# Pad rows written after the tables, x kept in DRAM during pass 1, four adjacency slots, one payload for both scatters

**Profile.** How to read it: one execution, slowest core, us unless ns; L and a number is a source line. 1 busy time by engine, 2 the same in 40 slices (tenths; PEclk the granted TensorE clock), 3 DMA queues, 4 the chain that set the end, 5 groups by cost and what they waited for, 6 DMA issues and landing times. The chain is left out here.

```text
span 1328.9 us, 38098 instructions
## 1 busy us (share of the span) xinstructions
PE 1024.4 (77%) x14777; PEld 951.3 (72%) x14777; DVE 1053.9 (79%) x2130; ACT 766.3 (58%) x1374; POOL 422.1 (32%) x421
## 2 busy tenths in 40 slices
PE   4388798878999999984699924799997111999992
PEld 4388798878999998984588823688886111888882
DVE  7498686568778978788788858999997867788885
ACT  3575475646687598562466616767773231666651
POOL 3441010111010004636776622200000577766600
PEclk9999999899999998998899967899999555999996
DMA  6367859987997722661232237789890223232114
GB/s 259 123 238 277 320 199 343 350 330 270 377 339 266 274 79 68 233 231 52 76 98 79 71 111 281 297 336 373 357 369 37 76 88 114 79 91 76 41 33 159
DMA packets 76226, 261.49 MB, mean 197 GB/s; under 512 B 11566, under 2 KB 21852, under 8 KB 55464
## 3 DMA queue, kind: packets, MB, share of 16 engines
q1 hardware_dynamic: 49448, 206.20, 42.8%
q10 hardware_dynamic: 17536, 36.21, 7.4%
q0 software_dynamic: 9088, 16.94, 3.8%
HBM read 204.06 MB, written 57.07 MB: 197 GB/s over the span
## 5 line engine op out<-in xcount | busy, mean ns | idle before, releaser
L1459 PE MATMUL banks<-rowops,m 128*128 128x130 f16 (+1 forms) x8192 | 491.0, 223 | 79.9 <-DVE m L1569 78.2
L1459 PEld LDWEIGHTS banks<-rowops,m 128*128 128x128 fp8e4 x8192 | 483.6, 99 | 86.2 <-DVE m L1569 52.9
L1331 ACT ACTIVATE pos<-f1g,col_steep 128x512 fp8e4<-128x512 f32 x512 | 322.2, 710 | 90.2 <-DVE m L1563 90.2
L1906 PE MATMUL agg<-ry,ah 128*128 128x258 f16 x1024 | 174.1, 276 | 17.4 <-ACT accg L1813 9.7
L1906 PE MATMUL agg<-ry,al 128*128 128x129 f16 x1024 | 173.4, 221 | 0.0
L1807 ACT ACTIVATE ah<-adjg 128x2048 f16<-128x2048 f32 x64 | 122.2, 1916 | 46.8 <-PE agg L1906 46.8
L1846 DVE TENSOR_TENSOR al<-adjg,ah 128x2048 f16<-128x2048 f32 x64 | 144.8, 2320 | 4.3 <-ACT ah L1807 3.4
L772 ACT ACTIVATE h32b<-banksb,b1b 128x256 f32<-128x256 f32 x220 | 92.0, 470 | 58.3 <-PE banksb L870 58.3
L1906 PEld LDWEIGHTS agg<-ry,ah 128*128 128x128 f16 x1024 | 100.4, 98 | 33.3 <-issue 11.3
L1270 POOL TENSOR_TENSOR vd<-xf,col_wd 128x512 f32<-128x512 f32 x16 | 20.8, 1301 | 286.9 <-DVE xf L1617 235.8
L1504 DVE TENSOR_SCALAR fresh<-adj 128x2048 fp8e4<-128x2048 f32 x48 | 63.0, 1312 | 52.0 <-DMA adj<-in_adj 51.9
(11 more groups left out here) (360 smaller groups left out, 1767.2 us busy)
## 6 DMA issues: line engine op xcount, KB each, us to landing
adj<-in_adj SPq DMA_DIRECT2D x96, 1024.0 KB, 5.7
adjg<-in_adj SPq DMA_DIRECT2D x64, 1024.0 KB, 7.4
x_rows<-pad ACTq DMA_DIRECT2D x8, 4420.0 KB, 25.8
adj<-x_rows SPq DMA_DIRECT2D x39, 130.0 KB, 2.1
xgb<-x_rows SPq DMA_DIRECT2D x39, 130.0 KB, 2.2
wfb<-in_L_ffn_W SPq DMA_DIRECT2D x18, 256.0 KB, 3.5
f1g<-f_row SPq DMA_DIRECT2D x16, 256.0 KB, 5.2
fresh<-in_L_ffn_W SPq DMA_DIRECT2D x16, 256.0 KB, 3.1
```

The source lines that it names most:

```text
L1331: ins = nc.scalar.activation(pos[:, n % 2, i, :], f1g[:, kg % 2, :], ACT.Sigmoid, bias=steep[:, jt:jt + 1], scale=STEEP, saturate=False)
L1459: mm = nc.tensor.matmul(sums_of(kg, t, o), m[:, n % RING, j, t * P:(t + 1) * P], operand(k, q, j, o, h), start=first, stop=last, skip_grou ...
L1906: mm = nc.tensor.matmul(bank[t][:, 0:W if part else 2 * W], (ah, al)[part][:, q % RING, jt % CJ, t * P:(t + 1) * P], ry[:, jt, 0, :] if pa ...
```

**Old kernel.**

| what | before |
|---|---|
| measured time, median of 3 runs | 1328.02 us (1327.06 to 1332.36) |
| the profiled execution's own time | 1331.05 us |
| its span in the profile | 1328.9 us |
| TensorE / VectorE / ScalarE / GpSimd busy | 1024.4 / 1053.9 / 766.3 / 422.1 us |
| TensorE's mean granted clock | 0.912 of full speed |
| DMA, mean over the span | 197 GB/s, 261.49 MB |

**Task.**

```python
def _L0_gnn_ref(x, h0, a, temp, adj, l):
    feat_1 = x @ a[:Fdim]
    feat_2 = x @ a[Fdim:]
    e = jax.nn.leaky_relu(feat_1 + feat_2.T, ALPHA)
    U = jax.nn.softmax(jnp.where(adj > 0, e, NEG_INF), axis=1)
    prop_u = U @ x                      # pass 1
    ...                                 # feat from prop_u, x and the row sums
    pu = U @ feat                       # pass 2
    ...
    return out

def _L0_ffn_ref(x, Wg, bg, W1, b1, W2, b2):
    top_w, top_i = jax.lax.top_k(xf @ Wg + bg, 2)
    top_w = jax.nn.softmax(top_w, axis=-1)
    ...
        h = jax.nn.gelu(xf @ W1[e] + b1[e], approximate=False)
        out = out + w_dense[:, e:e + 1] * (h @ W2[e] + b2[e])

def _L1_gnn_ref(x, adj, kernel, bias, beta):
    scale = jnp.reciprocal(jnp.sum(adj, axis=1) + beta)
    agg = adj @ x + beta[:, None] * x
    return scale[:, None] * agg @ kernel + bias

x = x + _L0_gnn_ref(_layernorm(x), L0_gnn_h0, L0_gnn_a, L0_gnn_temp, adj, 1)
x = x + _L0_ffn_ref(_layernorm(x)[None], ...)[0]
x = x + _L1_gnn_ref(_layernorm(x), adj, L1_gnn_kernel, L1_gnn_bias, L1_gnn_beta)
x = x + _L1_ffn_ref(_layernorm(x)[None], ...)[0]   # the same MoE plus a shared expert
```

**Patch.**

- The fills of `x_rows` go. Each expert's region grows by one block (`STRIDE`), and once the last table is known SyncE writes 256 pad rows behind each expert's last row, between the loads of units 8 and 9; one spare block is written early.
- `x` (2 MB) is written to DRAM before pass 1's streaming and loaded back near its end; its place serves as two more adjacency slots.
- A batch keeps one copy of its rows. The payload of the first choice is scattered (8 scatters), then, when these have landed, the payload is rewritten for the second choice and 8 more scatters go. The copy that doubled the rows (`pool_second`) goes.
- The scaled rows for pass 2 are split by ScalarE and VectorE some chunks later (`ROWS_AT`).
- Weights are staged through four buffers in both layers; the first table is computed while TensorE routes the last batch.

```diff
-ROWS = R * N + 8 * UW
+STRIDE = REGION + 1
+ROWS = (R * STRIDE + 1) * UW
...
-        self.stages = 4 if shared else 2
+        self.stages = 4
-        self.xr = [sb(f"xr{k}", [P, n, BT, 2, RW], F16) for k, n in enumerate((1, NB2 - 1))]
+        self.xr = [sb(f"xr{k}", [P, n, BT, RW], F16) for k, n in enumerate((1, NB2 - 1))]
+        self.second = sb("second", [P, 2, BT])
+        self.padded = sb("padded", [P, R], WORD)
...
         if u == FULL:
             after(sp, self.s_in[NB2 - 1], 2 * BT * 16)
             after(sp, self.s_tab, 2)
+            after(sp, self.s_pads, 16 * R)
+            after(sp, self.s_spare, 16)
...
+    def sp_pads(self, sp):
+        nc = self.core.nc
+        after(sp, self.s_tab, 2)
+        for e in range(R):
+            row = nc.values_load_multi_w_load_instructions(
+                self.padded[0:1, e:e + 1], engines=(mybir.EngineType.SP,), min_val=0, max_val=R * STRIDE * UW - UW,
+                skip_runtime_bounds_check_because="the row after an expert's last, within its region")[1][0]
+            rows = self.x_rows[bass.ds(row, UW), :].rearrange("(p t) f -> p t f", t=UT)
+            sp.dma_start(rows, self.core.pad[:, :, :].bitcast(WORD)).then_inc(self.s_pads.sem, 16)
+
+    def sp_units(self, sp):
+        for u in range(UNITS):
+            self.sp_unit(sp, u)
+            if u == XR:
+                self.sp_pads(sp)
...
-    def pool_second(self, pool, i):
-        after(pool, self.s_xl, 2 * i + 2)
-        rows = self.xr_of(i)
-        self.core.G.link(self.core.nc.gpsimd.tensor_copy(rows[:, :, 1, 0:2 * P], rows[:, :, 0, 0:2 * P]))
-
-    def pool_scatter(self, pool, i, j):
+    def pool_scatter(self, pool, i):
+        nc, G = self.core.nc, self.core.G
+        self.pool_ids(i, 0)
+        after(pool, self.s_slot, i + 1)
+        after(pool, self.s_pay, i + 1)
+        after(pool, self.s_xl, 2 * i + 2)
         for k in range(2):
-            nc.gpsimd.indirect_dma_start(self.x_rows, bass.IndirectOffsetOnAxis(self.slot[:, i, k, j:j + 1], 0),
-                                         self.xr_of(i)[:, j, k, :].bitcast(WORD), None).then_inc(self.s_in[i].sem, 16)
+            if k:
+                after(pool, self.s_in[i], BT * 16)
+                self.pool_ids(i, 1)
+                G.link(nc.gpsimd.tensor_copy(self.xr_of(i)[:, :, 2 * P + 2:2 * P + 4].bitcast(F32).squeeze(2), self.second[:, i % 2, :]))
+            for j in range(BT):
+                nc.gpsimd.indirect_dma_start(self.x_rows, bass.IndirectOffsetOnAxis(self.slot[:, i, k, j:j + 1], 0),
+                                             self.xr_of(i)[:, j, :].bitcast(WORD), None).then_inc(self.s_in[i].sem, 16)
...
-        if i == NB2 - 1:
-            after(pe, self.s_tab, 1)
...
+    ROWS_AT = (18, 26, 34, 42, 63, 65, 67, 73)
...
+        slot = [i % 4 if 8 <= i < NG * NQ - 4 else i % 2 for i in range(len(LOADS))]
+        used = [[j for j in range(i) if slot[j] == slot[i]] for i in range(len(LOADS))]
+        x_slots = x[:, :, :].rearrange("p t f -> p (t f)").rearrange("p (b j i) -> p b j i", b=2, j=CJ)
...
-                    if i >= 2:
-                        sp.wait_ge(s_edge, i - 1)
-                    sp.dma_start(adj[:, i % 2, :, :], io["adj"][n % (NG * NQ)]).then_inc(s_adj[i % 2], 16)
+                    if used[i]:
+                        sp.wait_ge(s_edge, used[i][-1] + 1)
+                    elif slot[i] >= 2:
+                        sp.wait_ge(s_saved, 16)
+                    sp.dma_start(adj_of(i), io["adj"][n % (NG * NQ)]).then_inc(s_adj[slot[i]], 16)
...
+                sp.wait_ge(s_res, NG)
+                sp.dma_start(x_kept, x[:, :, :]).then_inc(s_saved, 16)
                 for i in range(EARLY + 2, NG * NQ):
...
                 f1_group(NG + 1)
+                sp.wait_ge(s_edge, NG * NQ - 4)
+                sp.dma_start(x[:, :, :], x_kept).then_inc(s_back, 16)
...
-                sp.wait_ge(s_m2, NG * NQ)
-                for w in range(2):
+                moe.sp_spare(sp)
+                sp.wait_ge(s_pe, NG * NQ)
+                for w in range(4):
...
-                    if kg in FILLED and q == 2:
-                        fill(FILLED.index(kg))
-                    if NG * NQ <= n < NG * NQ + 12 and n % 3 == 1:
-                        fill(FILLS + (n - NG * NQ) // 3)
...
-                    if 1 <= kg <= HG and q == NQ - 1:
-                        hi_rows(1, kg - 1)
-                    if kg == NG - 1 and q >= NQ - 2:
-                        hi_rows(1, HG + q - (NQ - 2))
-                    if kg == NG and q == 0:
-                        hi_rows(1, HG + 2)
-                    if kg == NG and q == NQ - 1:
-                        hi_rows(1, NG - 1)
+                    if n in ROWS_AT:
+                        hi_rows(1, ROWS_AT.index(n))
...
                 moe.v_place(dve, 2)
-                moe.v_table(dve, False)
                 sums(NB - 1)
...
                     moe.v_lo(dve, 3, a)
+                moe.v_table(dve, False)
                 moe.v_choose(dve, 3)
```

More of the change, by code:

```diff
@@ L54 @@
 REGION = N // UW
-ROWS = R * N + 8 * UW
-PADS = 4
-FILLS = 4
+STRIDE = REGION + 1
+ROWS = (R * STRIDE + 1) * UW
 RW = 2 * P + 4
-FT = ROWS // P // FILLS // PADS
 XR = 8
@@ L132, in __init__ @@
         self.G = Ticks(nc.gpsimd, self.sem("gpsimd_chain"))
-        self.s_filled = [self.sem(f"slots_filled{h}") for h in range(2)]
+        self.pad = self.sb(ctx, "pad", [P, UT, RW], F16)
+        self.s_pad = self.sem("pad_rows_ready")
         self.signals = {}
@@ L373, in __init__ @@
                                   for k in range(2))
-        self.totals = route[:, 2 * BT * R:2 * BT * R + R]
+        self.totals = [banks[:, 1, 2, 2 * UW - R:2 * UW], route[:, 2 * BT * R:2 * BT * R + R]]
         E2, J2 = 2 * E, 2 * self.jobs
@@ L389, in __init__ @@
         self.s_in = [sem(f"batch_scattered{i}", 2 * BT * 16) for i in range(NB2)]
+        self.s_spare, self.s_pads = sem("spare_block_filled", 16), sem("pads_written", 16 * R)
         self.s_xg = [sem(f"unit_rows_loaded{r}", 16 * in_ring[r]) for r in range(XR)]
@@ L432, in sp_unit @@
             after(sp, self.s_tab, 2)
+            after(sp, self.s_pads, 16 * R)
+            after(sp, self.s_spare, 16)
         b = nc.values_load_multi_w_load_instructions(
-            self.blk[0:1, u:u + 1], engines=(mybir.EngineType.SP,), min_val=0, max_val=R * REGION,
+            self.blk[0:1, u:u + 1], engines=(mybir.EngineType.SP,), min_val=0, max_val=R * STRIDE,
             skip_runtime_bounds_check_because="the number of a block of rows, at most the last")[1][0]
@@ L439, in sp_unit, with sp_spare @@
         sp.dma_start(self.xg[:, r, :, :].bitcast(WORD), rows).then_inc(self.s_xg[r].sem, 16)
+    def sp_spare(self, sp):
+        rows = self.x_rows[R * STRIDE * UW:ROWS, :].rearrange("(p t) f -> p t f", t=UT)
+        sp.wait_ge(self.core.s_pad, 1)
+        sp.dma_start(rows, self.core.pad[:, :, :].bitcast(WORD)).then_inc(self.s_spare.sem, 16)
+    def sp_pads(self, sp):
[12 more added lines that the diff above has]
+                self.sp_pads(sp)
     def sp_got(self, sp, n, g):
@@ L459, in pool_constants @@
         for k in range(R):
-            nc.gpsimd.memset(self.region[:, k:k + 1], float(k * N))
+            nc.gpsimd.memset(self.region[:, k:k + 1], float(k * STRIDE * UW))
         G.tick(nc.gpsimd.memset(self.seen[:, 0, :], 0.0))
@@ L473, in pool_constants, with pool_ids @@
                                 pattern=[[0, 1]], channel_multiplier=1).then_inc(self.s_const.sem, 1)
-    def pool_ids(self, i):
-        ids = self.xr_of(i)[:, :, :, 2 * P:2 * P + 2].bitcast(WORD).squeeze(3)
-        self.core.G.link(self.core.nc.gpsimd.iota(ids, [[1, BT], [N, 2]], base=i * BT, channel_multiplier=NT))
+    def pool_ids(self, i, k):
+        ids = self.xr_of(i)[:, :, 2 * P:2 * P + 2].bitcast(WORD).squeeze(2)
+        self.core.G.link(self.core.nc.gpsimd.iota(ids, [[1, BT]], base=k * N + i * BT, channel_multiplier=NT))
     def pool_biases(self, pool):
@@ L488, in pool_biases @@
         nc.gpsimd.tensor_tensor(self.b2s[:, :, :], self.b2f[:, :, :], self.b2h[:, :, :], ALU.subtract).then_inc(self.s_bias.sem, 1)
-    def pool_second(self, pool, i):
-        after(pool, self.s_xl, 2 * i + 2)
-        rows = self.xr_of(i)
-        self.core.G.link(self.core.nc.gpsimd.tensor_copy(rows[:, :, 1, 0:2 * P], rows[:, :, 0, 0:2 * P]))
-    def pool_scatter(self, pool, i, j):
[L498 to L501, removed]
-            after(pool, self.s_xl, 2 * i + 2)
-        for k in range(2):
-            nc.gpsimd.indirect_dma_start(self.x_rows, bass.IndirectOffsetOnAxis(self.slot[:, i, k, j:j + 1], 0),
-                                         self.xr_of(i)[:, j, k, :].bitcast(WORD), None).then_inc(self.s_in[i].sem, 16)
+    def pool_scatter(self, pool, i):
[3 more added lines that the diff above has]
+        after(pool, self.s_pay, i + 1)
+        after(pool, self.s_xl, 2 * i + 2)
+        for k in range(2):
+            if k:
[5 more added lines that the diff above has]
```

(92 more changed lines are left out.)

**After the run.** Run time went down by 3.0%.

The changed kernel takes 1289.82 us (median of 4, 1285.81 to 1291.47) against 1329.8 us of the kernel before (median of 4), a ratio of 0.9695 with a 95% interval of 0.9663 to 0.9727: faster by about 40 us. The profiled execution took 1291.47 us, with a span of 1289.7 us.

What follows compares the result with a forecast made beforehand. Pass 1 was taken to be held by the chain loads, VectorE, masks, about 80 us above TensorE's pace. Gains of 50 us less 7, 3.5 and 8 gave about 32 us less: 1296 us, between 1272 and 1314 us.

Steps and rivals of the forecast that it cites:

- 46 us there: Pass 1 of the attention: of some 80 us above TensorE's pace, 46 us would go with most load waits.
- The sum: Whole kernel: 50 - 7 - 3.5 - 8, about 32 us less.
- 50 were counted: Attention's gain: 46 us in pass 1 and 4 us at the end of pass 2.
- 18.5 were counted: Losses outside the attention: routing 7 us in layer 2 and 3.5 in layer 1, pads 8 us.
- with nothing to load: Pass 2 stretch, 892 matmuls in 50 us without idle, read as TensorE's pace; pass 1 would need 230 us.
- The step that failed: Pass 1: four 4,420 KB fills share DMA engines with loads, only two slots hide it; most of 71 us load waits go.
- the late split of the scaled rows: Pass 1: splitting rows when ready removes part of ScalarE's 69.8 us wait for GpSimd, within the 46 us.
- four weight stages: End of pass 2: weights staged in four buffers gain 4 us.
- The wait between the two payloads: Routing: 2.5 us landing wait, with iota and copy 3.5 us a batch; about 7 us layer 2, 3.5 layer 1.
- The pads: SyncE's queue between the loads of units 8 and 9: a cost of 4 us per layer.
- Moving the table into a wait: First table computed during a wait: gives back nothing while unit 0 waits for scatters.

**Why the prediction was right, and where its steps were not.**

**The direction and the place were right.** Pass 1 was held by adjacency loads, and it gave most of the gain. Forecast were 46 us there; the first 71 chunks went from 321.5 to 271.9 us, 49.6 us less. The sum came out at about 32 us against 40 measured, because the attention gave 61 us where 50 were counted, while the rest cost 22 us where 18.5 were counted.

**One reading was wrong.** The prediction took TensorE's pace from 400 to 450 us of the kernel before, as a stretch "with nothing to load". In that stretch 13 adjacency loads were issued, through the same two slots and with no fill beside them:

```profile
adj<-in_adj SPq DMA_DIRECT2D x13, 1024.0 KB, 5.0
```

TensorE had no idle time there all the same, so the stretch was already a sign that two slots hold little up without fills. Its matmuls are also narrower (128 columns, 892 in 50 us) than those of pass 1 (130 columns, 860 in 50 us with no idle time), so pass 1 needs about 238 us and not 230.

**The step that failed is how the prediction shared out the cause.** It put the load waits down to the four fills, 4,420 KB each, on the same DMA engines as the loads, with only two slots to hide them, and counted the late split of the scaled rows as part of the gain. The runs show the main cause in the slots: with two slots only two loads are in flight, and that does not cover the time a load takes when other traffic lengthens it. The fills do lengthen a load, but they cost time only where there are two slots. The four numbers, with all else as changed:

| | two slots | four slots |
|---|---|---|
| fills' traffic in pass 1 | 1332.17 us | 1288.56 us |
| no fills | 1304.88 us | 1289.82 us |

Four slots alone, with the fills still there, give the whole gain (43.6 us). Taking the fills away alone gives 27.3 us, and once there are four slots it gives nothing.

The kernel before had 1331.54 us in the same comparison, but that equality is partly a balance: with the fills' traffic and two slots back, the attention is still 15.9 us shorter than before, and what follows it 17.6 us longer. Of the 49.6 us in the first 71 chunks, fills and slots together explain 42.7 us. What gives the other 6.9 us is not shown.

An estimate from the traces shows why. TensorE takes a chunk of 64 matmuls in 64 / 860 x 50 = 3.7 us. A slot is taken for the landing and for the 1.2 us of VectorE's edge operation, at the least. The loads from 180 to 280 us (number, KB, us to landing) in the kernel before, then with two slots and the fills' traffic, then with two slots and no fills:

```profile
adj<-in_adj SPq DMA_DIRECT2D x18, 1024.0 KB, 7.1
adj<-in_adj SPq DMA_DIRECT2D x18, 1024.0 KB, 8.2
adj<-in_adj SPq DMA_DIRECT2D x25, 1024.0 KB, 5.1
```

With two slots and fills a chunk takes (7.1 + 1.2) / 2 = 4.2 us at best in the kernel before, and (8.2 + 1.2) / 2 = 4.7 us with all else as changed: too slow. (Measured in the kernel before: 1,360 matmuls in these 100 us, 4.7 us a chunk.) With two slots and no fills it is 3.2 us, just enough, with little to spare for VectorE's other work. With four slots and fills, where the loads took about 10 us to land, it is (10 + 1.2) / 4 = 2.8 us, fast enough although every load lands later. The DMA engines were not the limit in the kernel before: from 180 to 280 us it moved 297 GB/s with their busy share at 0.80, and with four slots and the fills they moved 405 GB/s while TensorE had no idle time. The Trainium skill, Trainium Kernel Development and Optimization, Key Constraints, says that DMAs issued from different engines' queues run on the same 16 DMA engines and interleave. The trace agrees: with four slots, loads from SyncE's queue landed in 9.3 us beside fills from ScalarE's queue and in 5.3 us without (median of the loads into `adj`, 86 to 300 us).

**The late rows gave nothing in the run that tried it.** With the rows split at the old chunks, four slots and no fills, the kernel took 1288.4 us, though ScalarE again waited 54.0 us for GpSimd. A long wait of an engine that has time left was read as a cost. Beside slow loads the order of the rows was not tried, so it may be part of the 6.9 us above.

**The weights were sized about right, the end of the attention was not.** The prediction counted 4 us for four weight stages. With two stages again the kernel took 1293.72 us, 3.9 us more than the changed one, with intervals that overlap. But chunks 71 to 127 became 11.3 us shorter. With two stages they took 229.4 us, with four between 221 and 226.3 us, so the stages are 3 to 8 us of it, and the rest stays open.

**The scatters cost less than counted in layer 2 and more in layer 1; the pads cost more.** The wait between the two payloads, with the iota and the copy behind it, was estimated at 3.5 us a batch. The trace of the changed kernel shows one (GpSimd: start, us, idle before):

```profile
1013.19 0.96 POOL L531 DMA_INDIRECT x_rows<-xr0b,slotb  x1 [0.31 <-issue]
1015.61 0.14 POOL L506 IOTA xr0b<- 128x8 int32 x1 [1.46 <-DMA x_rows<-xr0b,slotb]
1015.81 0.20 POOL L529 COPY xr0b<-secondb 128x8 f32<-128x8 f32 x1
1016.29 0.99 POOL L531 DMA_INDIRECT x_rows<-xr0b,slotb  x1 [0.28 <-POOL xr0b L529]
```

The landing of 2.3 us counts from the issue, and 0.96 us of it lie under GpSimd's own issue, so it leaves 1.46 us of waiting. This first batch of layer 2 takes 23.2 us from its first scatter to its last, in place of 21.0 before. Unit 0 of layer 2 stands 3.4 us further behind the graph step, not 7. In layer 1 unit 0 stands 4.8 us further behind the last mask matmul, not 3.5.

The pads were counted at 4 us a layer; the unit stretches grew by 4.8 and 7.1 us. With the pads moved behind the load of unit 16 they came back to 136.8 and 180.7 us (135.6 and 179.5 before), below all six runs with the pads behind unit 8 (138.3 us and more, 183.9 us and more). So the pads' place is most of that loss. In layer 1 SyncE's queue waited 3.2 us for the last table and then took 7.7 us to issue eight pads, with no unit loaded meanwhile, until TensorE had used up what was loaded ahead and waited 1.6 us. The kernel's time moved by 4.6 us, within overlapping intervals. Moving the table into a wait was counted at nothing while unit 0 waits for scatters; no run tried it alone, but in layer 1 TensorE still waited 8.15 us for the load of unit 0.

**What to carry to other kernels.**

Before blaming traffic for a load wait, divide: (landing + hold time) / buffers against the consumer's time per tile. If that is too slow while the DMA engines have idle stretches, more loads in flight give the gain, and the other traffic may then cost nothing. Work put into a DMA-issuing queue holds back the loads behind it, by its own waits too, so place it where it does not wait and the consumer has some buffers loaded ahead. A wait total of an engine with time left is no term of a sum.

**What the runs showed of the hardware.**

With four slots and the fills' traffic, the DMA engines moved 405 GB/s from 180 to 280 us, 28.41 MB on the loads' queue and 11.85 MB on the fills', which a mean of 287 GB/s over pass 1 before did not suggest.

At the start of pass 1 VectorE's edge operation takes 2.06 us instead of 1.22, and the xor behind it 1.52 us instead of 0.68, whenever GpSimd scales rows beside them. VectorE, then GpSimd, in the changed kernel (start, us):

```profile
66.58 2.06 DVE L1514 TENSOR_SCALAR kept<-adj 128x2048 fp8e4<-128x2048 f32 x1
68.56 1.52 DVE L1579 TENSOR_TENSOR m<-kept,m 128x512 int32<-128x512 int32 x1
...
102.75 1.22 DVE L1514 TENSOR_SCALAR kept<-adj 128x2048 fp8e4<-128x2048 f32 x1
103.88 0.68 DVE L1579 TENSOR_TENSOR m<-kept,m 128x512 int32<-128x512 int32 x1
```

```profile
66.13 1.42 POOL L1306 TENSOR_TENSOR vd<-xf,col_wd 128x512 f32<-128x512 f32 x1 [1.83 <-DVE rowops L1564]
67.52 2.01 POOL L1306 TENSOR_TENSOR vb<-xf,col_wb 128x512 f32<-128x512 f32 x1
```

The edge operation that starts at 66.58 us is 0.84 us longer, about what is left of GpSimd's operation then (until 67.55 us). The xor that starts at 68.56 us is 0.84 us longer too, and GpSimd's next operation runs until 69.53 us. The Trainium skill, SBUF — State Buffer, section "SBUF: two separate sides", says that VectorE and GpSimd share a port pair as an exclusive lock, held for a whole instruction, and lists a VectorE operation with two inputs in SBUF among those that take it against a GpSimd operation that reads SBUF. The xor is such an operation, and its rows agree.

In both kernels TensorE starts the first five chunks 5.2 us apart, whatever the loads do, and VectorE works there without a break. In the changed kernel, where GpSimd has stopped, VectorE's next chunk, with the same five operations, takes 3.5 us (87.51 to 91.05 us): so the two lengthenings of 0.84 us are the difference.
